# Row maxima of blocks 1 to 3 written by small DMAs instead of PE transposes and an ACT cast

**Trace summary.** One profiled execution on the slowest core, in us unless ns is written; L12 is line 12 of the kernel. 1 busy time (PEld: TensorE's weight loads), 2 busy tenths in 40 slices (PEclk: granted clock), 3 DMA queues, 4 the chain that ended last, 5 costly groups with the idle time before them and its releaser, 6 DMA issues.

```text
span 72.2 us, 1366 instructions; the slowest of 8 cores (70.8 to 72.2 us)
## 1 busy us (share of the span) xinstructions
PE 66.4 (92%) x478; PEld 60.7 (84%) x478; DVE 41.5 (57%) x101; ACT 39.5 (55%) x81; POOL 10.2 (14%) x21
## 2 busy tenths in 40 slices
PE   4999969799999999999999998999998999999950
PEld 4997346699999997999799997997987999999940
DVE  0000599996537917962277248942599669867050
ACT  0800556793563568355963597459946656464500
POOL 7600130049200000000000000000004264200000
PEclk9999999999999999999999999999999999999999
DMA  0845600000000000000000000000000000022202
GB/s 1 198 167 134 265 0 0 0 0 0 0 9 0 0 0 0 0 0 9 0 5 0 0 5 0 0 9 0 0 0 0 0 0 0 0 79 75 73 0 73
DMA packets 1524, 1.99 MB, mean 28 GB/s; under 512 B 173, under 2 KB 1134, under 8 KB 1518
## 3 DMA queue, kind: packets, MB, share of 16 engines
q1 hardware_dynamic: 1296, 1.77, 7.4%
q10 hardware_dynamic: 222, 0.14, 1.1%
HBM read 1.38 MB, written 0.52 MB: 26 GB/s over the span
## 4 chain that ended last, share of the span: by engine, by line
PE 80%; ACT 7%; DVE 7%; issue 2%; DVEq 0%
PE acc L400 32%; PE nat L344 10%; PE st L440 8%; PE st L370 5%; PE st L373 5%; PE st L371 5%; PE post L326 3%; PE post L419 2%; PE post L352 2%; ACT hid_f L462 2%; ACT hid L462 2%; DVE part_max L584 2%; PE post L400 2%; PE acc L309 2%; PE post L411 1%
## 5 line engine op out<-in xcount | busy, mean ns | idle before, releaser
L496 ACT ACTIVATE probs<-st 128x512 f32<-128x512 f32 x32 | 19.1, 596 | 12.3 <-PE st L371 6.3
L584 DVE TENSOR_REDUCE part_max<-nat 128x1 f32<-128x512 f32 x32 | 21.3, 686 | 4.6 <-PE nat L344 4.1
L400 PE MATMUL acc<-g_val,probs 128*128 128x129 f32 x128 | 16.9, 274 | 0.0
L400 PEld LDWEIGHTS acc<-g_val,probs 128*128 128x128 f32 x128 | 15.7, 191 | 0.0
L400 PE MATMUL acc<-v_val,probs 128*128 128x129 f32 x112 | 15.2, 275 | 0.0
L400 PEld LDWEIGHTS acc<-v_val,probs 128*128 128x128 f32 x112 | 13.9, 191 | 0.1
L370 PE MATMUL st<-theta,phi 128*128 128x256 f32 x32 | 9.1, 305 | 0.5 <-ACT theta_max L509 0.5
L731 POOL TENSOR_SCALAR first<-acc_q,factor 128x129 f32<-128x129 f32 x6 | 3.6, 614 | 39.7 <-ACT factor L512 39.7
L371 PE MATMUL st<-theta_max,phi_one 65*128 65x256 f32 x32 | 8.4, 283 | 0.0
L344 PE MATMUL nat<-phi_one,theta_max 65*128 65x512 f32 x16 | 7.0, 466 | 0.9 <-DVE part_max L584 0.7
L373 PE MATMUL st<-q,k 128*128 128x256 f32 x32 | 7.2, 305 | 0.2 <-ACT q L509 0.2
(11 more groups left out here) (69 smaller groups left out, 78.4 us busy)
## 6 DMA issues: line engine op xcount, KB each, us to landing
x_sb<-x_dram SPq DMA_DIRECT2D x2, 256.0 KB, 3.8
xt<-x_turned_dram SPq DMA_DIRECT2D x1, 512.0 KB, 3.7
out_dram<-res SPq DMA_DIRECT2D x3, 128.0 KB, 2.1
w_late<-late_dram SPq DMA_DIRECT2D x1, 192.0 KB, 3.7
out_dram<-res SPq DMA_DIRECT2D x2, 64.0 KB, 1.6
w_first<-w_dram ACTq DMA_DIRECT2D x1, 68.0 KB, 3.7
w_value<-value_dram ACTq DMA_DIRECT2D x1, 65.0 KB
```

The lines of the kernel that those rows point to most:

```text
L400: last = mm(sums_of(n, c), probs[t, u][:, i, chunk(c)], value[:, 2 * u + i, :], start=clears, stop=u == units[-1] and i == 1, skip_group_c ...
L496: run(probs[t, u][:, :, :], st[n % 2][:, :].rearrange("p (m n) -> p m n", m=2), ACT.Exp).then_inc(probs_ready, 1)
L584: vec.reduce_max(part_max[:, layer, c, h:h + 1], nat[NAT_RING["nat", n]][:, :], AX.X, negate=False).then_inc(part_max_ready, 1)
```

**Timings so far.**

- Time, median of 3: 74.03 us (73.68 to 76.0)
- Profiled execution, its own time: 74.0 us
- Its span, slowest core: 72.2 us (cores 70.8 to 72.2)
- Granted TensorE clock of the cores: 0.995 to 1.0
- PE busy: 66.4 us, 92% of the span
- DVE busy: 41.5 us, 57%
- ACT busy: 39.5 us, 55%
- Chain that ended last: PE 80%, ACT 7%, DVE 7%, issue 2%

**Task.**

```python
# layer 1 (64 inner channels)
phi    = w_phi @ x + b_phi                     # (64, 1024)
theta  = (w_theta @ x + b_theta).T             # (1024, 64)
g      = (w_g @ x + b_g).T                     # (1024, 64)
attn   = softmax(theta @ phi, axis=-1)         # (1024, 1024)
x1     = w_mask @ (attn @ g).T + b_mask + x    # (128, 1024)
# layer 2 (16 inner channels)
q, k   = conv_block(x1, w1a, b1a, w1b, b1b), conv_block(x1, w2a, b2a, w2b, b2b)
out    = x1 + x1 @ softmax(q.T @ k, axis=-1).T
```

**Modification.** For blocks 1, 2 and 3 the PE step that transposes `negmax` against the identity into a `nat` bank is gone from the list, and with it the ACT cast that copied the row from there into `theta_max`. The SyncE queue waits for the maximum of the block and issues two DMAs, each of which reads one column of 128 values of `negmax` and writes it as 128 consecutive elements of row 64 of `theta_max`. The `st` steps of these blocks wait for both DMAs. Block 0 and the second layer are as before. As the `negmax` steps of blocks 1 to 3 no longer take a `nat` bank, the `nat` steps after them take the two banks in strict turn.

```diff
@@ STEPS @@
-    ("st", 0, 2), ("values", 0, 1), "nat", ("negmax", 1, 0),
+    ("st", 0, 2), ("values", 0, 1), "nat",
     ("st", 0, 3), ("values", 0, 2), "nat",
     ("st", 1, 0), ("values", 0, 3), "nat",
...
-    ("st", 1, 2), ("values", 1, 1), ("conv", 0), "nat", ("negmax", 2, 0),
+    ("st", 1, 2), ("values", 1, 1), ("conv", 0), "nat",
     ("st", 1, 3), ("values", 1, 2), ("k", 0), ("q", 0), "nat",
     ("st", 2, 0), ("values", 1, 3), "nat",
...
-    ("st", 2, 3), ("negmax", 3, 0), ("values", 2, 2), ("k", 1), ("q", 1),
+    ("st", 2, 3), ("values", 2, 2), ("k", 1), ("q", 1),
     ("st", 3, 0), ("values", 2, 3), "nat",
@@ placed @@
         def placed(t, h):
 
-            return negmax_placed[t, h], 1
+            return negmax_placed[t, h], 32 if by_dma(t) else 1
+
+        def by_dma(t):
+            return 0 < t < QUARTERS
@@ the SyncE queue, between the loads and the stores @@
+            for t in range(1, QUARTERS):
+
+                sp.wait_ge(negmax_ready, NEGMAX[t, 0] + 1)
+                for i in range(2):
+                    sp.dma_start(theta_max[MAX_ROW_0:MAX_ROW_0 + 1, chunk(2 * t + i)].bitcast(f32),
+                                 negmax[:, t, 0, i:i + 1].bitcast(f32)).then_inc(negmax_placed[t, 0], 16)
```

**After the run.** Slower: a run takes 7.0% more time than it did.

The changed kernel takes 80.07 us (median of 4 runs, 78.63 to 81.27), 1.070 of the kernel before, with a 95% interval of 1.064 to 1.076. Its profiled execution took 78.63 us with a span of 76.8 us, against 74.0 us and 72.2 us before.

A forecast was written before the change was run, and what follows sets the result against it. TensorE, busy 92% of the span, was taken to bound the kernel where the change acts. Block 1 +0.33 us, block 2 -0.35 us and block 3 -0.2 us summed to -0.2 us: 73.8 us, between 73.1 and 75.1.

The forecast's parts named there:

- The gain of what is removed: On TensorE's chain in blocks 1 to 3: removing transposes, bank wait and cast wait gains 0.22, 0.35 and 0.2 us.
- The landing time: From a block's maximum to both row DMAs landed: 2.3 us estimated, the only price being a 64 KB store's 1.6 us.
- Block 1 waits: Before block 1's first score product: TensorE stands 0.55 us for the row, +0.33 us net of the removed transposes.
- Block 2 is hidden: At block 2: scores start 3.2 us after the maximum, so the transfer costs nothing; 0.35 us gained from the bank wait.
- Block 3 is hidden: At block 3: 2.95 us between maximum and scores hide the transfer; 0.2 us gained from the ScalarE cast wait.
- The way to the other side: Blocks 1 to 3: slow 4-byte pieces, 3.2 us to landing, net +1.5 us, 75.5 us; slower by over 2%: 0.18.

**Why the prediction was wrong.**

Forecast were 73.8 us, between 73.1 and 75.1; measured were 80.07 us, 1.070 of the kernel before. The main cause is that the second small DMA of blocks 1 and 3 lands 2.8 to 4.25 us after its issue, because one of TensorE's own instruction fetches is under way on the DMA engines at that moment. TensorE stands still until the row is there, and the cores that kept their clock behind the transfers lost 1.9 to 3.0 us there. With TensorE's stream shifted by 48 instructions, so that the fetches fall earlier, all these DMAs landed in 1.9 to 2.4 us, the wait for block 3 was gone, and the cores at full clock took 72.2 to 72.5 us in place of 73.3 to 75.2 us. A second part of the measured time isn't the late rows' doing: on the slowest core of the profiled execution 2.4 us more had passed before the first transfer was issued, with the clock at half for part of that time.

The span of the slowest core rose from 72.2 to 76.8 us. To take that sum apart, each core is cut at the moment when block 1's maximum is ready; nothing of the transfers lies ahead of it. Behind it the cores of one kernel differ by 0.2 us (0.4 us with the fetches moved), as long as no row is late:

| Part of the slowest core's 4.6 us | us | From |
|---|---|---|
| Ahead of block 1's maximum, half clock from 11.5 us on | +2.4 | ready at 18.45 us before, at 20.83 us in the changed kernel |
| Behind it: the transposes, the casts and the bank wait go | -0.9 | 53.8 to 52.9 us with no rows written at all |
| Behind it: rows by DMA that nothing delays | +1.0 | 52.9 to 53.9 us with the fetches moved |
| Behind it: the fetches beside the DMAs of blocks 1 and 3 | +2.1 | 53.9 to 56.0 us in the changed kernel |

On core 6, at full clock throughout, nothing is lost ahead of the maximum and the fetches cost 2.9 us (53.9 to 56.8 us). On cores 0, 3, 4 and 7 half clock after a wait comes on top, 57.8 to 58.4 us in all. The rows compare single profiled executions.

Point by point:

- **The gain of what is removed: right.** The prediction counted 0.22 us for block 1's transposes, 0.35 us for a bank wait ahead of block 2 and 0.2 us for block 3's cast, together about 0.8 us. With the rows neither written nor waited for, the kernel took 73.06 us, 0.989 of before (0.984 to 0.994), 1.0 us less.
- **The landing time: the step that failed.** It took 2.3 us from the maximum to both landings, from the one price in the profile, a 64 KB store of 1.6 us. Undisturbed, the chain from the maximum is 0.51 us to issue the first DMA, 0.04 us, 2.00 us for the second, 0.04 us: 2.6 us. Of the 2.3 us, 0.7 us were left for the second issue and the hops, which took 0.6 us; the landing itself took 2.0 us and not 1.6 us. That alone would have been harmless: from block 1's maximum to the end the kernel with the fetches moved took 53.8 to 54.2 us, against 53.8 to 54.0 us before. What broke the forecast is that it took the landing for one figure that nothing else can change. Disturbed, it is 3.5 us (block 1) and 4.7 us (block 3) on the core that kept its clock.
- **Block 1 waits: right in kind, too small.** Forecast were 0.55 us; the wait was 0.7 to 0.8 us with the fetches moved and 1.5 to 2.0 us in the changed kernel.
- **Block 2 is hidden: right.** With the DMAs for block 2 alone the kernel took 0.995 of before (0.992 to 0.997).
- **Block 3 is hidden: wrong.** The prediction counted 2.95 us between the maximum and the scores, enough for 2.6 us but not for 4.7 us. TensorE waited 0.9 to 1.9 us for this row, 1.85 us on the slowest core at full clock.
- **The way to the other side was named and priced too low.** It was slow pieces of 4 bytes, 3.2 us for all three blocks alike and +1.5 us. Here it was not the size of the pieces: block 2's pair, of the same shape, landed in 2.0 us in the same execution. The delay hangs on what else runs at that moment.
- **The clock was left out.** The forecast had a wait of 0.55 us and no cost behind it. TensorE stood 1.8 to 2.0 us for block 1 on cores 0, 3 and 7 and 1.9 us for block 3 on core 4, and about two microseconds or less after it started again each of them was granted half clock (1.2 GHz) for a time; cores 1, 5 and 6 stood up to 1.9 us and kept 2.4 GHz. Behind block 1's maximum the four took 1.0 to 2.5 us longer than the cores that kept the clock there. With 1.3 us of filler work in each wait every core of the profiled execution stayed at 1.000, and the ratio was 1.044 (1.037 to 1.050) in place of 1.070. That difference isn't the price of the waits alone, since half clock on the slowest core of the changed kernel began ahead of the first row DMA, where the filler does nothing. What brings on that early fall is open: one core at 0.954 was also seen in 3 of 20 further runs of the kernel before, and in each of the four runs of the changed kernel a core was at 0.954 or lower, but for three of these no trace tells when it fell. Part of the distance between 73.8 us and 80.07 us may thus be chance.

How a fetch of one engine's instructions delays a DMA of another is seen in the queues. On core 6, at full clock throughout, one packet of the instruction queue took 1.0 us of a DMA engine beside block 1 and 2.0 us beside block 3, and the DMAs there landed 0.9 us and 2.2 us later than block 2's, beside which no fetch ran. That the fetch is TensorE's follows from its moving when only TensorE's stream was lengthened (from 19.5 to 14.5 us and from 35.5 to 32.5 us). The Trainium skill, "Runtime: NRT & Kernel Launch", section "Instruction fetch mechanics", says that each sequencer streams its program in blocks of 16 KiB by a DMA queue of its own, and that crossing a block is "mostly hidden". The trace agrees on the size (one packet of 0.02 MB); no wait of TensorE for its own fetch shows, but the DMA beside it was late, and TensorE then waited for that DMA. The Trainium skill, "DMA: Bandwidth & Descriptors", section "Queues, rings and completion order", says that each engine takes turns between the queues it has work for, a packet at a time. By that rule a row's share on that one engine waits for the fetch's packet, and the landing of the whole DMA with it; the two delays of 0.9 and 2.2 us agree, but no run here shows which piece waited on which engine.

**What to carry to other kernels.**

A small DMA in a dependency is not a constant. Count the maximum over all of its engines and everything that may run beside it, and ask for slack: here 2.6 us from the producer to the reader when nothing was in the way, 4.8 us at worst. If the bounding engine's own instruction stream is long enough to be fetched during the kernel, look in the trace for where its fetches fall: in the profiled execution one lay beside the same two blocks on all eight cores. Where many cores or runs differ by their clock, cut each at a moment ahead of the change's first effect and compare what is behind it, before the whole is put down to the change. A median of landings over a group hides the two that matter; read the chain for each block. And if the bounding engine is TensorE, price a wait with what the clock does after it.

**What the runs showed of the hardware.**

- A DMA of 128 pieces of 4 bytes between partitions landed 1.9 to 2.2 us after issue when no fetch ran beside it (2.4 us once, with a fetch begun just ahead of it), and an issue took SyncE 0.47 to 0.6 us (0.8 and 0.9 us once each in the run with the fetches moved), so a second DMA starts half a microsecond late.
- A fetch of instructions, one packet of about 0.02 MB, beside it went with a landing of 2.8 to 4.25 us on all eight cores.
- 96 extra semaphore waits in TensorE's stream were free between the warm-up products (block 1's second DMA at 18.88 us on core 6, 18.97 us without them), but cost 1.7 us where they were put before the max scores and behind block 0's transposes (on core 1, at full clock), and there the clock fell on seven of eight cores.
